# Convolution block on eight cores: the last two row pairs are projected in plain fp32

**Trace summary.** The page is one execution under the profiler, slowest core; times in us unless marked ns, Lnnn a source line. Parts: engine busy times, 40 slices in busy tenths (PEclk is TensorE's granted clock), DMA queues, the critical chain, the costliest instruction groups (busy, mean ns, idle before and its releaser), DMA issues.

```text
span 536.8 us, 8790 instructions; the slowest of 8 cores (531.0 to 536.8 us)
## 1 busy us (share of the span) xinstructions
PE 494.0 (92%) x2964; PEld 411.8 (77%) x2964; DVE 487.1 (91%) x524; ACT 426.5 (79%) x499; POOL 425.5 (79%) x202
## 2 busy tenths in 40 slices
PE   1466689999999999999999999999999999999976
PEld 0243578888888888888888888888888788888964
DVE  3469889999999999999999999999999899999973
ACT  3276578898888888888988888888898788888750
POOL 4336669988888899899888888988989798986550
PEclk9999799999999999999999999999999999999997
DMA  6653566677766777776676667777678866655441
GB/s 134 134 118 80 118 158 158 172 176 168 188 170 186 182 179 197 178 173 169 165 183 172 184 183 173 197 197 158 146 186 182 183 165 177 143 158 119 115 120 78
DMA packets 62575, 86.20 MB, mean 161 GB/s; under 512 B 15940, under 2 KB 49348, under 8 KB 62532
## 3 DMA queue, kind: packets, MB, share of 16 engines
q1 hardware_dynamic: 62532, 85.65, 64.7%
HBM read 34.50 MB, written 16.91 MB: 96 GB/s over the span
## 4 chain that ended last, share of the span: by engine, by line
PE 81%; POOL 3%; issue 2%; ACT 2%; POOLq 0%; DVE 0%; ACTq 0%
PE p_blk L833 31%; PE p_b L772 15%; PE p_a L772 15%; PE p_o L854 8%; PE p_o L851 7%; PE p_blk L785 3%; POOL z_lo L355 1%; POOL s_lo L347 1%; ACT z_hi L492 1%; PE p_a L833 1%; PE p_b L851 0%; POOL xn L324 0%; POOLq L87 0%; POOL xn_lo L331 0%; PE p_b L854 0%
## 5 line engine op out<-in xcount | busy, mean ns | idle before, releaser
L680 DVE SCALAR_TENSOR_TENSOR p_tap<-y,wdw,p_tap 128x1024 f32<-128x1024 f32 (+1 forms) x240 | 290.3, 1216 | 6.5 <-ACT p_tap L464 0.7
L833 PE MATMUL p_blk<-yb_hi,block_lo 128*128 128x256 f32 x488 | 138.4, 284 | 6.0 <-DVE ms_row L635 4.4
L833 PE MATMUL p_blk<-yb_hi,block_hi 128*128 128x256 f32 x488 | 138.0, 283 | 0.0
L833 PE MATMUL p_blk<-yb_lo,block_hi 128*128 128x256 f32 x488 | 137.9, 283 | 0.0
L355 POOL TENSOR_TENSOR z_lo<-z,z_hi 128x1024 fp32r<-128x1024 f32 x31 | 74.7, 2410 | 40.6 <-ACT z_hi L492 40.6
L833 PEld LDWEIGHTS p_blk<-yb_hi,block_lo 128*128 128x128 f32 x488 | 92.6, 190 | 12.6 <-issue 7.4
L421 ACT ACTIVATE sig<-p_b,bin_half 128x1024 f32<-128x1024 f32 (+1 forms) x66 | 72.6, 1100 | 36.9 <-PE p_b L772 36.8
L833 PEld LDWEIGHTS p_blk<-yb_hi,block_hi 128*128 128x128 f32 x488 | 92.6, 190 | 5.1
L833 PEld LDWEIGHTS p_blk<-yb_lo,block_hi 128*128 128x128 f32 x488 | 92.8, 190 | 0.0
L339 POOL TENSOR_TENSOR yb_lo<-yb,yb_hi 128x1024 fp32r<-128x1024 f32 x33 | 73.0, 2211 | 21.6 <-ACT yb_hi L441 21.6
L324 POOL TENSOR_TENSOR xn<-xr,rinv_b 128x1024 f32<-128x1024 f32 x30 | 72.4, 2414 | 13.1 <-DMA rinv_b<-rinv_dram 12.9
(11 more groups left out here) (90 smaller groups left out, 926.0 us busy)
## 6 DMA issues: line engine op xcount, KB each, us to landing
yb<-y SPq DMA_DIRECT2D x132, 128.0 KB, 3.6
xr<-x SPq DMA_DIRECT2D x32, 512.0 KB, 4.5
rinv_b<-rinv_dram SPq DMA_DIRECT2D x32, 512.0 KB, 5.3
z<-zb SPq DMA_DIRECT2D x128, 128.0 KB, 3.2
out<-xr SPq DMA_DIRECT2D x28, 512.0 KB, 3.1
out<-xr SPq DMA_DIRECT2D x8, 256.0 KB, 2.7
ms_sb<-ms_row SPq DMA_DIRECT2D x33, 4.0 KB
rinv_dram<-rinv SPq DMA_DIRECT2D x33, 4.0 KB, 3.2
```

The costliest lines, as they stand in the source:

```text
L680: last = nc.vector.scalar_tensor_tensor(out=after[:, r:r + n, :], in0=y1[:, at:at + n, kw:kw + T], scalar=wdw[:, kh * KW + kw:kh * KW + kw ...
L833: last = nc.tensor.matmul(conv_bank(n), w[:, g, dp, dj, :], v[:, (m + dp) % BLOCK_SLOTS, g, dj:dj + TB], start=i == 0, stop=i == len(todo) ...
```

**Old kernel.**

| | before |
|---|---|
| time, median of 3 runs | 537.16 us (536.84 to 538.8) |
| profiled execution, its own time | 538.97 us |
| its span on the slowest core (core 6) | 536.8 us (cores: 531.0 to 536.8) |
| TensorE matmul busy (PE) | 494.0 us, 92% |
| VectorE busy (DVE) | 487.1 us, 91% |
| ScalarE busy (ACT) | 426.5 us, 79% |
| GpSimd busy (POOL) | 425.5 us, 79% |
| TensorE in the 6 us from 519 us | 3.06 us busy |
| TensorE in the last 6 us | 2.53 us busy |

**Task.**

```python
# x: (B, C, F, T) = (4, 128, 128, 512), H = 2 * C = 256
y = x * rsqrt(mean(x * x, axis=1) + 1e-6) * g_norm
ab = einsum('oc,bcft->boft', w_in, y) + b_in        # 512 rows out
a, b = ab[:, :H], ab[:, H:]
y = a * sigmoid(b)
y = depthwise_conv3x3(y, w_dw) + b_dw               # causal along T, padded by 1 along F
y = silu(y)
out = einsum('co,boft->bcft', w_out, y) + b_out
return x + out
```

**Modification.** The last two pairs (PLAIN = 2) are projected with one plain fp32 matmul for s1 and one for z0 per row, with the unsplit weights `wout`, in place of the six passes. Their high and low parts are no longer made. The projection waits for s1 itself and for the landing of z0's moves. s1 of the last pair is written to the buffer of `xn`, which is free by then, so that it need not wait for s1 of the pair before to be read.

```diff
@@ -12,6 +12,7 @@
 G = 128 // Q
 X_SLOTS, Y1_SLOTS, BLOCK_SLOTS = 9, 4, 4
 FAST = 4
+PLAIN = 2
 FIRST = (1, 0)
 TAPS = [(1, 1), (1, 2)] + [(kh, kw) for kh in (0, 2) for kw in range(KW)]
 
@@ -139,6 +140,11 @@
         s1_lo = sb("s1_lo", [128, 2, ROWS, PH, TB], f32r)
 
         win = s1[:, :, :, :].rearrange("p r t j -> p (r t j)")[:, 0:2 * HB * 128]
+
+        def s1_of(m):
+
+            last = xn[:, :].rearrange("p (r t j) -> p r t j", r=ROWS, t=PH)
+            return last if m == PAIRS - 1 else s1[:, :, :, :]
 
         def front(m):
 
@@ -385,9 +391,7 @@
                     xn_low(s + 1)
             s1_low(PAIRS - 3)
             block_low(PAIRS)
-            s1_low(PAIRS - 2)
             z0_low(PAIRS - 3)
-            z0_low(PAIRS - 2)
 
         @blk.scalar
         def _(act):
@@ -470,9 +474,11 @@
                 if not valid(m, PAIRS):
                     return
                 act.wait_ge(tap_done, len(TAPS) * (m + 1))
-                if m >= 1:
+                if m == PAIRS - 1:
+                    act.wait_ge(xn_lo_ready, FRONTS)
+                elif m >= 1:
                     act.wait_ge(s1_lo_ready, m)
-                nc.scalar.activation(s1[:, :, :, :], z1[:, :, :].rearrange("p r (j t) -> p r t j", t=PH),
+                nc.scalar.activation(s1_of(m), z1[:, :, :].rearrange("p r (j t) -> p r t j", t=PH),
                                      ACT.Silu, bias=bdw_sb[:, 1:2]).then_inc(z1_ready, 1)
 
             def s1_high(m):
@@ -553,16 +559,12 @@
             silu_taps(PAIRS - 2)
             silu_block(PAIRS - 2, 2)
             silu_block(PAIRS - 2, 3)
-            s1_high(PAIRS - 2)
             silu_block(PAIRS - 1, 0)
             z0_high(PAIRS - 3)
             silu_block(PAIRS - 1, 1)
             silu_block(PAIRS - 1, 2)
             silu_block(PAIRS - 1, 3)
             silu_taps(PAIRS - 1)
-            z0_high(PAIRS - 2)
-            s1_high(PAIRS - 1)
-            z0_high(PAIRS - 1)
 
         @blk.vector
         def _(dve):
@@ -757,10 +759,8 @@
             tap(PAIRS - 1, 7)
             add_residual(PAIRS - 3, 0)
             add_residual(PAIRS - 3, 1)
-            s1_low(PAIRS - 1)
             add_residual(PAIRS - 2, 0)
             add_residual(PAIRS - 2, 1)
-            z0_low(PAIRS - 1)
             add_residual(PAIRS - 1, 0)
             add_residual(PAIRS - 1, 1)
 
@@ -841,12 +841,19 @@
                 n = ROWS * m + r
                 if n == 0:
                     pe.wait_ge(wout_ready, 1)
-                pe.wait_ge(s1_lo_ready, m + 1)
+                plain = m >= PAIRS - PLAIN
+                pe.wait_ge(*((z1_ready, m + 1) if plain else (s1_lo_ready, m + 1)))
                 if n == TWO_OUT + 1:
                     pe.wait_ge(tanh_ready, UNITS)
                 elif n >= 1:
                     pe.wait_ge(o_ready, n if n <= TWO_OUT else n - 1)
                 bank = out_bank(n)
+                if plain:
+                    nc.tensor.matmul(bank, wout[:, 1, :], s1_of(m)[:, r, :, :], start=True, stop=False)
+                    pe.wait_ge(z_moved[m % 2], Z_MOVES * (m // 2 + 1))
+                    nc.tensor.matmul(bank, wout[:, 0, :], z0[:, m % 2, PH * r:PH * (r + 1), :], start=False,
+                                     stop=True).then_inc(p_o_ready, 1)
+                    return
                 for w, z in ((wout_lo, s1_hi), (wout_hi, s1_hi), (wout_hi, s1_lo)):
                     nc.tensor.matmul(bank, w[:, 1, :], z[:, m % 2, r, :, :], start=w is wout_lo, stop=False)
                 pe.wait_ge(z0_lo_ready, m + 1)
```

**After the run.** Change in run time: -1.0%.

The changed kernel takes 533.88 us (median of 7 runs) beside 538.46 us for the kernel before (median of 7 runs, 535.94 to 541.75). The ratio is 0.9895, with a 95% interval of 0.9853 to 0.9938; times 538.46 us that is a gain of 5.7 us (3.3 to 7.9). In two of the seven runs the cores of one die ran at a lower granted clock, which the comparison leaves out; the other five took 531.9 to 533.89 us, with a median of 532.54.

What follows compares the result with a forecast made beforehand. The prediction took TensorE's tail as bound by a chain of waits for splits; eight plain matmuls (7.4 us) without waits would bring the last residual add 6.6 us earlier, giving 530.5 us, range 529.2 to 532.3 us.

Steps and rivals of the forecast that it cites:

- The sum for one core: Tail: eight plain matmuls, 7.4 us from 519.5, put the last residual add near 527.0 instead of 533.57, 6.6 us earlier.
- The plain matmul: TensorE's last two pairs: four passes, about 0.92 us per 512 columns; eight take 7.4 us against 5.5 us for twenty-four passes.
- The split ahead of the pair before these two: Projection of the pair before the last two: it loses a GpSimd split ahead of its own, worth 0.1 us.
- The clock: TensorE in the tail: plain matmuls follow at full clock; counter-case: it falls, a pass costs about 0.42 us, eight matmuls 13.6 us.
- a late move of z0: Counter-case in the tail: late z0 moves add 1.5 us; with a fallen clock, time about 538.3 us; chance of slower 0.02.
- the second wait: Tail before the change: TensorE idles 2.94 us for z0's low part, the same again for the last pair, then clock 0.78.
- the last step: From the last residual add 6.6 us earlier, with the final store the same, to 530.5 us, range 529.2 to 532.3 us.
- all operands are ready in time: Tail: plain matmuls' operands precede TensorE's need; z0's eight moves issued by 519.84, the last pair's wanted some 4 us later.

**Why the prediction was right about the tail and wrong about the time.**

**The main cause of the measured outcome.** The last two pairs' projections no longer wait for the splits, which make the high and low parts of z0 and s1. The tail, from VectorE's last tap to its last residual add, fell from 15.33 to 17.53 us (by core) to 10.29 us. With plain matmuls that waited for the splits as before, the tail was 15.42 to 17.15 us and the time 537.41 us, 1.0018 times that of the kernel before (0.9988 to 1.0048). With neither splits nor plain matmuls (six passes on the parts that earlier pairs had left in the buffers, which leaves the last two pairs' own s1 and z0 out of the output) the tail was 8.92 us. So all of the gain is the removed waits and the clock that fell behind them, and the plain form gives 1.37 us back.

**The sum for one core.** The prediction took the slowest core before, core 6, and expected the last residual add 6.6 us earlier. Its tail there was 17.53 us and is 10.30 us, so 7.2 us. TensorE on core 6 before the change, behind its first wait for a split (2.94 us of idle time, ended at 523.31) (start us, us, engine, line, operation, count, idle before):

```profile
523.90 0.63 PE L854 MATMUL p_o<-z_hi,wout_hi 128*128 128x512 f32 x1
524.33 0.63 PE L854 MATMUL p_o<-z_lo,wout_hi 128*128 128x512 f32 x1
...
526.77 0.40 PE L854 MATMUL p_b<-z_lo,wout_hi 128*128 128x512 f32 x1
527.00 0.40 PE L851 MATMUL p_o<-s_hi,wout_lo 128*128 128x512 f32 x1
...
527.47 0.39 PE L851 MATMUL p_o<-s_lo,wout_hi 128*128 128x512 f32 x1
529.64 0.50 PE L854 MATMUL p_o<-z_hi,wout_lo 128*128 128x512 f32 x1 [1.77 <-DVE z_lo L694]
...
532.90 0.63 PE L854 MATMUL p_b<-z_lo,wout_hi 128*128 128x512 f32 x1
```

By the starts of the matmuls the 7.2 us are: waits of TensorE, 5.3 us (3.11 us and 1.94 us ahead of the last two pairs' z0, counted from 0.229 us behind the start of the pass before, and 0.25 us for the pair before them); plus 3.26 us, as eighteen passes behind the two waits took 7.38 us (3.69 us each nine) instead of 18 x 0.229 us; less 1.38 us by which eight plain matmuls (6.86 us) are longer than twenty-four passes (5.48 us).

**The plain matmul was sized a little too high.** It was put at four passes of 0.23 us, 0.92 us, from the two records that a plain fp32 matmul leaves; it takes 0.857 us, which is 3.75 times one pass of the three-pass form, 0.229 us. Over eight that is 0.5 us. The split ahead of the pair before these two was put at 0.1 us; without it 0.25 us are saved. The Trainium skill ("FP8 and Floating Point Precision", TensorE Precision Notes) says that true FP32 takes four passes through the array; by that number one pass of the plain form would be 0.214 us (an estimate, 0.857 / 4). The trace shows two records for each plain matmul, and no run here shows the single passes.

That the forecast gain of 6.6 us comes near the mean over the cores, 6.25 us, is in part luck: matmuls taken 0.5 us too long in all offset a core whose tail was the longest of the eight.

**The clock.** The prediction held that without waits the clock stays up; it does, at 1.00 from 519 to 531 us on core 0, and the tail is as long on the other seven cores. Nor did a late move of z0 hold TensorE up: the eight plain matmuls start at even distances of 0.857 us. Its reading of the clock before was rough: it took the second wait for one like the first (2.94 us) and the clock as low from there on. On core 6 the second wait was 1.77 us, and passes already started 0.43 us apart behind the first one; the 0.78 from 525 to 531 us is a mean over slow passes and others that start 0.23 us apart. The Trainium skill ("TensorE: Matmul & The Clock Gate", What's actually happening) describes the throttled clock as the default state and activity as what releases it; the trace agrees as far as core 6 before shows: 2.94 us of idle time, and then passes that start 0.43 us apart instead of 0.23. On core 3 before, nine passes started 0.23 us apart (the first 0.34 us) behind the same 2.94 us of idle time, and the slow ones came only behind its second wait.

**What failed: the last step, from one core's gain to the time and its range.** The prediction took 6.6 us off the 537.16 us of three runs and set 530.5 us, with 532.3 us as the upper end; the median is 533.88 us, and 532.54 us in the five runs that are compared. The gain itself, 5.7 us, lies within the 4.9 to 8.0 us for which that range stands. Of the 2.0 us between 530.5 and 532.54 us, 1.3 us are the base and 0.7 us the gain (5.9 us between the two medians in place of 6.6). Three terms were taken as fixed which are not:

- The base. The kernel before took 537.16 us in three runs and 538.46 us in seven, from 535.94 to 541.75.
- The gain of other cores. Core 6 was the one on which the clock fell longest. On cores 4 and 7 it fell for fewer passes, and their tail was 15.33 and 15.37 us; they gain 5.0 and 5.1 us. The mean over the cores is 6.25 us, near the measured 5.7 us (3.3 to 7.9).
- The stages ahead of the tail. The time is that of the slowest core. Which core that is depends on when its pipeline starts (the first pair's last tap began at 53.7 to 57.9 us over the cores before, latest on core 6) and on single stages of up to 18.4 us instead of 14.8, in which by the waits of GpSimd a DMA of `rinv_b` lands late (7.2 us in place of 5.0 on core 2). In the profiled execution after the change the long stages put the start of the slowest core's tail at 518.50 us, 2.46 us later than before, and 7.24 - 2.46 = 4.8 us were left of the gain in span. In three other kernels with the same code ahead of the tail (splits put back, six passes on older parts, s1 of the last pair in its own buffer) the last tap started at 509.65 to 515.14 us over the cores; so nothing ties the delay to the change. With the splits put back no stage from the fifth on was over 14.9 us, and the last taps were still 4.1 us apart, from the start and the first four stages alone. Why the DMAs of four cores were late in the one execution was not tried.

A range that keeps the right mechanism has to be as wide as the spread that the profile before already shows: its cores' spans lay between 531.0 and 536.8 us, and its last taps between 510.68 and 516.04 us.

**The place of the last pair's s1** was not named in the sum, only counted on in the claim that all operands are ready in time. The plain matmuls read s1 itself, so that its own buffer comes free only when the pair before is projected. With s1 of the last pair written there, TensorE waited 1.36 us and the tail was 11.92 us instead of 10.29. The buffer of `xn` is thus no part of the old waits that were removed; it avoids a new one.

**What to carry to other kernels.**

At the end of a pipeline there is nothing left to hide preparation behind, so a form that costs TensorE more (0.857 us in place of 0.69 us for 512 columns here) can win if it drops the splits from the chain; find this by the idle time ahead of the matmuls and the engine that ended it. Count such a gain on every core and not on the slowest alone, and judge a change at the end by a length that starts at its own entry: here the tail was steady to 0.01 us, while the time moved by several us for reasons ahead of it. The range of a forecast of the time must hold those too.

**What the runs showed of the hardware that was not expected.**

- The same wait costs clock on some cores and none on others. With plain matmuls that waited for the splits, TensorE idled 2.77 us ahead of the last pair but one's z0 on core 0 and on core 1; from 524 to 527 us the granted clock was 0.50 (1.2 GHz) on core 0 and 1.00 (2.4 GHz) on core 1, and the tails were 16.79 and 15.42 us. A wait of 1.36 us, with s1 of the last pair in its own buffer, left it at 1.00 in the stretch behind it on the core looked at, and the tail alike to 0.01 us on all eight. A wait ahead of the tail cost clock too: in the profile after the change, in the stage of 18.4 us on core 2, TensorE idled 1.77 us until 410.89 us, and the clock was 0.50 from 412 to 414 us.
- The clock can fall after the wait rather than in it: with plain matmuls that waited for the splits it was, on core 0, 0.96 from 521 to 524 us, in which the wait ended at 522.39, and 0.50 in the next 3 us, in which TensorE was busy throughout.
- With no wait of TensorE in it, the tail is the same to 0.01 us on all eight cores: 10.29 or 10.30 us with plain matmuls, 8.92 or 8.93 us with six passes on older parts.
